# Attention and mixture-of-experts block on one core: stores of the later batches moved behind the loads of the third and fourth head

### What does this kernel compute?

```python
xn = layernorm(x)                                       # x: (4, 1024, 128)
y = xn.reshape(b, t, 16, 8).transpose(0, 2, 1, 3)
scores = einsum('bhtk,bhsk->bhts', y, y) / sqrt(8)
attn = softmax(scores, axis=-1)
o = einsum('bhts,bsc->bhtc', attn, xn)                  # 16 heads x 128 values
x = x + layernorm(o.transpose(0, 2, 1, 3).reshape(b, t, 2048) @ weight)
x = x + layernorm(ffn(layernorm(x)))                    # mix, gate, top 2 of 8 experts, silu(g) * u, down
```

### What was edited?

The stores of the transposes of batches 1 to 3 (twelve) and the four stores of rows of batches 1 and 2 leave their place ahead of the third head. What stays ahead of it are the stores of batch 0, the two stores of rows of batch 3 with a semaphore of their own, and the copy of the values that needs them. Behind the stack loads of head 2 come the transposes of batches 3 and 1 (8 stores, 4 MB), behind those of head 3 the rows of batch 1 and all of batch 2 (8 stores, 4 MB), each ahead of that head's weights. The wait for a batch's stores now stands at the start of that batch's own heads.

```diff
-            store_transposes(NB - 1, slice(0, PPB), parts_stored[NB - 1])
-            store_rows_of_x(NB - 1)
-            sp.wait_ge(parts_stored[0], 16 * PARTS)
-            sp.wait_ge(parts_stored[NB - 1], NSTORE)
-            sp.wait_ge(xn_hi_ready, 1)
-            sp.wait_ge(xn_lo_ready, 1)
+            store_rows_of_x(NB - 1, last_rows_stored)
+            sp.wait_ge(last_rows_stored, 2 * 16)
             for val in (val_hi, val_lo):
                 sp.dma_start(val[1][:].bitcast(F32), val[0][:].bitcast(F32)).then_inc(val_loaded[1], 16)
-            for b in range(1, NB - 1):
-                store_transposes(b, slice(0, PPB), parts_stored[b])
-                store_rows_of_x(b)
-            for b in range(1, NB - 1):
-                sp.wait_ge(parts_stored[b], NSTORE)
+            sp.wait_ge(parts_stored[0], 16 * PARTS)
+
+            def store_ahead(j):
+
+                if j == 2:
+                    store_transposes(NB - 1, slice(0, PPB), parts_stored[NB - 1])
+                    store_transposes(1, slice(0, PPB), parts_stored[1])
+                elif j == 3:
+                    store_rows_of_x(1, parts_stored[1])
+                    store_transposes(2, slice(0, PPB), parts_stored[2])
+                    store_rows_of_x(2, parts_stored[2])
...
                     need(sp, scores_ready, 2 * GROUPS * (q - 1))
                     load_stacks(it, j)
+                    if low == 0:
+                        store_ahead(j)
                     need(sp, proj_ready, 2 * (q - 1))
                     load_weights(it, j)
...
             for b in range(1, NB):
+                sp.wait_ge(parts_stored[b], NSTORE if b < NB - 1 else 16 * PARTS)
                 iteration(b * IPB, b * IPB, new_batch=b)
```

More of the change, by code:

```diff
@@ L54 @@
 NVAL = 16 * 2
-NSTORE = 16 * 6
+NSTORE = 16 * (PARTS + 2)
 E = 8
@@ L240, in build @@
         parts_stored = [sem(f"parts_stored{b}") for b in range(NB)]
+        last_rows_stored = sem("last_rows_stored")
         stack_loaded = [sem(f"stack_loaded{i}") for i in range(2)]
@@ L373, in store_transposes, with store_rows_of_x @@
                                  xt[b][pairs.start * 2 * HS:pairs.stop * 2 * HS].bitcast(F32)).then_inc(stored, 16)
-            def store_rows_of_x(b):
+            def store_rows_of_x(b, stored):
                 sp.wait_ge(xn_hi_ready, b + 1)
@@ L378, in store_rows_of_x @@
                 for part, rows_part in enumerate((xn_hi, xn_lo)):
-                    sp.dma_start(xn_dram[b, part], rows_part[b].bitcast(F32)).then_inc(parts_stored[b], 16)
+                    sp.dma_start(xn_dram[b, part], rows_part[b].bitcast(F32)).then_inc(stored, 16)
             def load_stacks(it, j):
```

### What did one profiled run look like?

The page is one execution under the profiler, slowest core; times in us unless marked ns, Lnnn a source line. Parts: engine busy times, 40 slices in busy tenths (PEclk is TensorE's granted clock), DMA queues, the critical chain, the costliest instruction groups (busy, mean ns, idle before and its releaser), DMA issues.

```text
span 1399.6 us, 24411 instructions
## 1 busy us (share of the span) xinstructions
PE 1245.0 (89%) x6759; PEld 964.0 (69%) x6760; DVE 1094.5 (78%) x2264; ACT 1151.0 (82%) x2029; POOL 321.9 (23%) x307
## 2 busy tenths in 40 slices
PE   2679999999999999999999999999995239999970
PEld 2457777777777777777777777777774228888860
DVE  6658888888889988889889898889887883443438
ACT  5769999999999999999999999999991226666645
POOL 6000000000111111111111121111112455666645
PEclk9989999999999999999999999999997559999995
DMA  4911111122111112211111131111104001111125
GB/s 127 327 50 37 35 37 47 34 64 74 43 35 35 47 43 68 64 40 42 44 34 37 50 98 38 34 37 42 47 23 181 23 8 43 45 47 47 45 60 155
DMA packets 61731, 83.43 MB, mean 60 GB/s; under 512 B 9360, under 2 KB 38160, under 8 KB 61424
## 3 DMA queue, kind: packets, MB, share of 16 engines
q1 hardware_dynamic: 57136, 73.50, 18.2%
q0 software_dynamic: 4544, 9.32, 2.4%
HBM read 61.35 MB, written 20.38 MB: 58 GB/s over the span
## 4 chain that ended last, share of the span: by engine, by line
PE 84%; DVE 8%; SPq 2%; DMA 2%; issue 2%; ACT 1%; POOL 1%; DVEq 0%; ACTq 0%; POOLq 0%
PE ps_acc L653 51%; PE ps_acc L665 8%; PE ps_s L621 8%; PE ps_s L821 7%; PE ps_acc L809 4%; PE ps_acc L802 2%; SPq L372 2%; DVE stats L1011 1%; DVE acc L1021 1%; DVE tile_hot L1286 1%; DVE z_t L1284 1%; DVE acc L1064 1%; PE ps_acc L829 1%; PE ps_acc L694 1%; DMA gu_raw<-back_dram 1%
## 5 line engine op out<-in xcount | busy, mean ns | idle before, releaser
L913 ACT ACTIVATE e_full<-ps_s 128x1024 f32<-128x1024 f32 x512 | 524.1, 1044 | 53.2 <-PE ps_s L621 53.2
L653 PE MATMUL ps_acc<-e_hi,val_hi 128*128 128x512 f32 x1024 | 431.6, 421 | 0.0
L923 ACT ACTIVATE e_hi<-e_full 128x1024 fp32r<-128x1024 f32 (+1 forms) x512 | 410.4, 870 | 0.0
L653 PE MATMUL ps_acc<-e_lo,val_hi 128*128 128x512 f32 x1024 | 404.8, 395 | 0.0
L653 PE MATMUL ps_acc<-e_hi,val_lo 128*128 128x512 f32 x1024 | 401.4, 392 | 0.0
L1159 DVE TENSOR_TENSOR e_lo<-e_full,e_hi 128x1024 fp32r<-128x1024 f32 x256 | 313.0, 1223 | 63.6 <-ACT e_hi L923 61.8
L1162 DVE TENSOR_TENSOR e_lo<-e_full,e_hi 128x1024 fp32r<-128x1024 f32 x256 | 312.0, 1219 | 0.0
L653 PEld LDWEIGHTS ps_acc<-e_hi,val_hi 128*128 128x128 f32 x1024 | 192.7, 188 | 92.4 <-issue 57.3
L653 PEld LDWEIGHTS ps_acc<-e_hi,val_lo 128*128 128x128 f32 x1024 | 193.2, 189 | 45.5
L653 PEld LDWEIGHTS ps_acc<-e_lo,val_hi 128*128 128x128 f32 x1024 | 193.4, 189 | 32.0
L1157 DVE CAST e_hi<-e_full 128x512 fp32r<-128x512 f32 x256 | 107.4, 419 | 78.3 <-ACT e_full L913 61.5
(11 more groups left out here) (181 smaller groups left out, 1325.8 us busy)
## 6 DMA issues: line engine op xcount, KB each, us to landing
stack_l<-xt_dram SPq DMA_DIRECT2D x128, 128.0 KB
stack_r<-xt_dram SPq DMA_DIRECT2D x256, 64.0 KB
xt_dram<-staged SPq DMA_DIRECT2D x12, 512.0 KB, 6.0
w_head<-w_attn SPq DMA_DIRECT2D x64, 64.0 KB, 1.8
gu_raw<-gu_w SPq DMA_DIRECT2D x1, 4096.0 KB, 12.4
val_hi<-xn_dram SPq DMA_DIRECT2D x6, 512.0 KB, 3.8
val_lo<-xn_dram SPq DMA_DIRECT2D x6, 512.0 KB, 4.9
x_sb<-x SPq DMA_DIRECT2D x4, 512.0 KB, 5.8
```

The lines of the kernel that those rows point to most:

```text
L653: last = pe.matmul(ps_acc[j % 2][:, half, :], v[val][:, s, :], e[ring][:, 2 * side + half, :], start=(i == 0 and side == 0 and n == 0), st ...
L913: act.activation(e_full[:, slot % 2, 2 * side:2 * side + 2, :], ps_s[:, 2 * side:2 * side + 2, :], ACT.Exp, scale=SCALE, accum_out=z_sum[j ...
L923: act.activation(e_hi[i % RING][:, units, :], e_full[:, slot % 2, units, :], ACT.Copy).then_inc(hi_act, 1)
```

### How fast was the old version?

| what | before |
|---|---|
| time, median of 3 (lowest to highest) | 1403.43 us (1402.62 to 1403.91) |
| profiled execution, time and span | 1401.32 us, 1399.6 us |
| mean granted TensorE clock | 0.949 |
| busy: PE, DVE, ACT, POOL | 89%, 78%, 82%, 23% |
| chain that ended last | PE 84%, DVE 8%, DMA 2%, SP queue 2% |
| busy in 60 to 70 us: PE, DMA; clock | 2.17 us, 0.98; 0.72 |
| busy in 70 to 80 us: PE, DMA; clock | 1.78 us, 0.23; 0.50 |
| busy in 170 to 270 us: PE, ACT, DVE; clock | 100.00 us, 96.60 us, 84.02 us; 1.00 |
| `w_head` loads issued at | 84.03, 99.43, 114.99, 130.40 us |

### Did it help?

The edit saved 1.4% of the run time.

The kernel after takes 1383.57 us (median of 4, 1383.02 to 1384.62) against 1403.03 us for the kernel before (median of 4, 1402.48 to 1403.91): ratio 0.9862, 95% interval 0.9845 to 0.9879, so 19.4 us less (17.0 to 21.7 us). The ratio is an estimate of its own and need not be the quotient of the two medians.

The account below looks back on a forecast made before the run. The prediction took TensorE to bound the attention stage; removing its 16.05 us wait and 1.3 us of half clock gives 17.3 us, so 1403.4 - 17.3 = 1386.1 us, range 1384.0 to 1389.5 us.

Parts of the forecast that it names:

- the wait goes away whole: Attention, third head: TensorE's wait for the stacks, 16.05 us, disappears entirely because their loads are issued at 43 to 45 us.
- The thin margin: Attention, fifth head: its stacks land near 88 us and are needed near 92 us, so no new wait.
- the strongest case against: Attention, fourth and fifth heads: stores clog the queue, TensorE waits twice some 9 us, clock down after each; about 1405 us.
- the clock behind the wait: Attention, third head: TensorE at half clock takes 3.03 us for a stretch that took 1.70 us before; 1.3 us more.
- The mis-sized term: Attention, third head: wait of 16.05 us plus 1.3 us of half clock behind it, 17.3 us saved.

### Why was the prediction right in kind and its range missed?

**What sets the outcome.** The kernel before put the loads of the third head's transposed inputs (its stacks) in one queue behind 8 MB of stores for later batches and behind a wait for those stores, and TensorE stood idle for them: 16.05 us in one trace of the kernel before and 19.34 us in another. With the loads ahead of the stores the wait is 0, and TensorE is busy 30.00 of the 30 us from 60 to 90 us where it was busy 13.95 and 10.66 us. With the stores left in place and only the queue's wait for them moved to where their data is read, the kernel took 1401.62 us, 2.5 us less, and TensorE still waited 14.66 us. So the order in the queue is the main cause, and the wait for the stores a small part of it (2.5 us by the timing, 3 to 4 us in the traces).

On this queue the rows agree with the Trainium skill, DMA: Bandwidth & Descriptors, section Queues, rings and completion order: on each DMA engine the descriptors of a queue are consumed in the order of the ring. The loads issued at 68.27 us, behind the last store, were used at 77.24 us, while those issued from 71.67 us, after the stores had landed, were used at 78.22 us. No run puts the loads on another queue, so it is not shown how much of these 9.0 us is the order of the ring and how much is that loads and stores share the DMA engines.

**Right: the wait goes away whole, and nothing takes its place.** The stacks were forecast to be issued at 43 to 45 us, and the first was at 42.95 us. The moved stores go out in two blocks of eight; the second was forecast to end near 82 us, and its issue ended at 79.37 us. The thin margin for the fifth head's loads behind it (forecast: landing near 88 us, need near 92 us) held: its loads were issued from 82.51 us and its first scores began at 92.38 us without a wait. With all sixteen stores in one block the fourth head waited 0.82 us and the kernel took 1386.03 us. So the strongest case against, that the moved stores make two new waits of 9 us, was far off. The forecast that ScalarE and VectorE would give little of the gain back held: the two first traces stood 18.0 us apart at the third head and still 18.2 us at the last head's scores.

**Right, but too small in size: the clock behind the wait.** The forecast took 1.3 us for the half clock at which TensorE runs on after the wait. From the third head's first scores to its second group of scores the kernel after takes 4.28 us and the kernel before 5.70 us in its first trace, 1.42 us more. This loss is not fixed. In other traces with a long wait it was 2.3 us (6.59 us for the same stretch, with only the wait for the stores moved) and 2.9 us (7.20 us, second trace of the kernel before). With 80 unused products run in the wait, so that TensorE never idled, the stretch took 4.31 us, which shows that the clock alone makes the loss. The Trainium skill, TensorE: Matmul & The Clock Gate, section Loop structure matters more than you think, names the pattern, a long DMA wait behind which the products run cold; by that rule the clock falls in the wait, and the trace agrees: granted clock 0.50 from 70 to 80 us, 1.2 GHz, and products of 0.63 us behind it instead of 0.39 us.

**Wrong: the step from the trace to the time.** The forecast summed 17.3 us from one execution and took it from the median of others, 1403.4 us. That execution was a quick one, and its own time said so: 1401.32 us, where the timed ones took 1402.62 to 1403.91 us. Of the kernel's 50 timed executions in all runs one was quicker (1401.27 us). The mis-sized term is the wait with its clock, 17.3 us in the sum. It measured 17.5 us in that trace and 22.3 us in a second one of the same program, whose execution took 1406.9 us; the timed differences, 19.4 and 20.3 us, lie between. Taken from its own execution the sum gives 1401.3 - 17.3 = 1384.0 us, within 0.5 us of the 1383.57 us measured; the second trace gives 1406.9 - 22.3 = 1384.6 us in the same way.

**Why the median holds more than that trace.** What the change removes is also what made the kernel before spread. Its length depends on how fast 8 MB of stores drain, and on when the clock returns. The third head's loads were issued at 71.67, 71.97, 72.83 and 74.40 us in four traces of kernels with the stores and the wait in their old place, and 71.67 us, the earliest, is the trace that the forecast used. In the one of 72.83 us (68 unused products in the wait) 18.4 us passed from the end of the projection to the third head's first scores (61.44 to 79.81 us), and the stretch behind lost 1.55 us: 19.9 us, close to the timed difference, where the forecast's trace has 17.5 us. The clock moved too. The mean granted clock of 46 executions of the kernel before was 0.945 to 0.949; the 18 at 0.949 took 1403.0 us in the median and the 17 at 0.945 or 0.946 took 1404.8 us. The forecast's trace had 0.949. Timed executions of the kernel before ran from 1401.27 to 1406.90 us; the kernel after, with the queue off its path, ran from 1382.86 to 1384.62 us in eight. A fall from a spread-out wait to a fixed end is worth the typical wait, not the wait of the one traced execution. How wait and clock share the median's 19.4 to 20.3 us was not traced execution by execution, and stays open. The first head's products got fast earlier in the first trace of the kernel after (0.55 us); that was chance. In its second trace that head's projection starts at 61.04 instead of 60.56 us, and in the kernel before it starts at 61.11 us in one trace and at 60.76 us in the other.

### What carries over to other kernels?

In a queue that carries both the next tile's loads and stores for much later, issue the loads first and put the stores into the gaps in which the queue would only wait for the engines; wait for a store where its data is read, not where it was issued. Before subtracting a wait seen in one trace from a median, put the traced execution's own time beside the timed ones: where it lies outside them, subtract from it, or widen the range on the side of the typical wait. A wait behind a long drain of stores varies from execution to execution, and so does the time at half clock behind it (here not in step with the wait), so removing the wait gains the typical size of both, and much of the spread goes with it (standard deviation 1.2 us before, 0.6 us after).

### What did the runs show that was not expected?

- With an unchanged program the wait for one queue's drain was 16.05 us in one execution and 19.34 us in another, and the last store's issue ended at 67.44 and 70.07 us. From 50 to 60 us the DMA engines moved 347 GB/s in the first and 288 GB/s in the second, from 60 to 70 us 352 and 336 GB/s.
- The loss at half clock behind the wait was 1.4, 2.3 and 2.9 us in three traces, for the same work and behind waits of 16.05, 14.66 and 19.34 us: the longer wait did not always cost more.
- With 68 unused products in the wait TensorE idled only 2.92 us behind them, and the clock fell all the same, 0.1 us after the next scores had begun (0.72 us for these, then 0.63 us for a product). The stretch behind lost 1.55 us (5.83 against 4.28 us), no less than behind the wait of 16.05 us without them.
- The granted clock reads 1.00 from 40 to 50 us in the kernel before, where the first head's products take 0.63 us until 46.87 us and 0.39 us from 48.40 us on. At the start of the attention the duration of a product tells the clock, and this row does not.
